# A graph-convolution kernel on eight cores: node degrees taken from the operator's last column, the first splits reordered, two low-part subtractions moved from GpSimd to VectorE

## The chip, the cores and the metric

The kernel runs on 8 cores of one Trainium2 chip, and they share no work: every core takes 16 of the 128 graphs and does all of the work on them, with no exchange between cores. The time is that of the slowest core, in microseconds (us) of the device. On each core five engines run their own instruction streams and meet only through semaphores: TensorE (PE in the profile; its weight loads are PEld), VectorE (DVE), ScalarE (ACT), GpSimd (POOL) and SyncE (SP, which issues all DMAs here).

## The reference

For each graph (128 nodes, 512 features) with an adjacency matrix `adj`:

```python
H  = (adj != 0);  w = adj[0]                      # w: first row, a weight per hyperedge
D  = 1 / (H @ w)      (0 where the sum is 0)      # per node
Be = 1 / H.sum(over nodes)                        # per hyperedge
conv(x, W, b) = D * (H @ (Be * (H.T @ (x @ W.T)))) + b
h   = layer_norm(relu(conv(x, W1, b1)), gamma, beta)      # 1024 wide
y   = conv(h, W2, b2) + x                                 # 512 wide
out = layer_norm(x + y)                                   # no scale, no shift
```

Everything is float32. `D H Be H.T` is one 128x128 matrix per graph, the operator G.

## The kernel before, in words

A core works through 4 batches of 4 graphs. In a batch it forms G for the four graphs, multiplies it with x (`aggregate_x`, into the PSUM banks `p_at`), multiplies by W1 in eight tiles of 128 hidden rows (`hidden`, into `p_main`; ReLU in ScalarE's `relu`), multiplies by W2 graph by graph (`project`), normalises, multiplies by G again (`aggregate_y`) and adds the residual.

**Split operands.** The large products run on float32r operands, so each operand is split in a high part (a copy rounded to float32r, made by ScalarE) and a low part (original minus high part, made by VectorE). A product is three matmuls: high*high, low*high, high*low. `w1h`/`w1l`, `w2h`/`w2l`, `ath`/`atl` (G times x), `rh`/`rl` (the ReLU result), `yh`/`yl` and `gth`/`gtl` (G itself, for `aggregate_y`) are such pairs. Two low parts are made by GpSimd instead: that of the third quarter of W1 (L1015, once) and `gtl` (L1023, once in each batch).

**The operator.** VectorE's `edge_scales(b)` makes H (`ht_sb`), copies w into column 128 of `beht_w`, and scales H by Be into columns 0 to 127. TensorE's `operator(b)` multiplies the two: `S` lies in columns 0 to 127 of each graph, and in column 128 the sum H @ w, from which `scale_operator(b)` on VectorE takes D and scales the first two graphs; ScalarE scales the other two. In batch 0 column 128 is not computed with S. `first_degrees` computes it ahead, in four matmuls of one column each, into `p_at[0]`. TensorE then transposes (`transpose_operator`) and ScalarE copies the result out (`copy_gt`).

**The start (batch 0).** TensorE's order is written out at L482 to L491. `keep_warm(n)` issues n matmuls on a tile of ones whose results nobody reads; each float32 matmul is two passes on the engine, and the trace counts the passes (n=8 is x16). SP loads in this order on one queue: the adjacency of batch 0, the first half of x and of W1's first quarter, the second halves, W1's quarters 1, 2 and 3 (0.5 MB each), the first half of W2 (1 MB), the adjacency of batch 1; the second half of W2 (1 MB) is issued when the low parts of W1's quarters 0 and 1 are done (L264, L265).

While TensorE forms G times x in four tiles and multiplies each at once by the first W1 quarter (`first_hidden`), ScalarE (L592 to L608) and VectorE (L882 to L897) split tiles of G times x and quarters of W1 in turns, in an order written by hand. After that ScalarE makes three tiles of `w2h`, and VectorE adds up gamma-weighted rows of W2 (`add_gamma`). Both need the first half of W2 to have landed.

**The rest of batch 0.** VectorE makes, for each of the eight hidden tiles, `rl` (L910) and running sums (L764 to L776), and between these the low parts of W2, two weighted sums over W2, and in `edge_scales(1)` (after tile 2) and `scale_operator(1)` (after tile 5) the operator of the next batch. TensorE's hidden tile ht needs the ReLU result of tile ht-3 on ScalarE (`r_ready`), since there are three `p_main` banks. Batches 1 to 3 are the same without the W2 work.

**Who waits for the low parts that move.** `w1l` of quarter 2 is needed by TensorE at hidden tile 4 of batch 0. `gtl` is needed by the first `aggregate_y` of its batch (L430), and by ScalarE's `copy_gt` of the next batch (L541), which overwrites `gt`. `gth` is made by ScalarE after the ReLU of tile 2 (L615).

## Time and profile before

| | us |
|---|---|
| median of 3 runs | 241.83 (241.5 to 242.82) |
| profiled execution, its own time | 241.51 |
| its span, slowest core (core 4) | 240.0 |
| spans of the eight cores | 237.8, 237.8, 237.5, 239.9, 240.0, 239.8, 237.4, 238.5 |
| PE busy on core 4 | 224.8 (94%) |
| DVE busy | 182.9 (76%) |
| ACT busy | 111.5 (46%) |
| POOL busy | 32.3 (13%) |

The span goes from the first to the last instruction of a core; the time of a run is 1.51 us more than the span of the slowest core in this execution. Busy times are averages over stages that differ much: batch 0 (up to about 78 us) holds nearly all of the loading and splitting. The rows below are of two cores: core 4, the longest, and core 6, the shortest.

### The profile page before, as it was taken

To read this page: it belongs to the slowest core of one execution; us is meant where nothing else is said; L and a number is where in the kernel's file an instruction comes from. 1 tells how busy PE (TensorE), PEld (TensorE's weight loads), DVE (VectorE), ACT (ScalarE), POOL (GpSimd) and SP (SyncE) were. 2 spreads that over 40 slices of the span, in tenths; PEclk is the share of its full clock that TensorE was granted. 3 is DMA by queue.
4 is the path that set the end of the run, shared out by engine and by line. 5 is a ranking of instruction groups with operands and counts; after the bars stand their busy time and mean duration, and the time that the engine had idled before them with its cause. 6 is when DMAs were issued, how large, how long until landed. Compare 5 with 4: busy or idle time off the path is not lost.

```text
span 240.0 us, 3851 instructions; the slowest of 8 cores (237.4 to 240.0 us)
## 1 busy us (share of the span) xinstructions
PE 224.8 (94%) x1073; PEld 186.1 (78%) x1073; DVE 182.9 (76%) x369; ACT 111.5 (46%) x189; POOL 32.3 (13%) x47
## 2 busy tenths in 40 slices
PE   7999995699988999999999999999999999999980
PEld 7988774488867888888888888888888888888770
DVE  4357999998889769994975589984875479657782
ACT  2268957631241587741223678621232877601121
POOL 1004020000202314000010331001011150001022
PEclk9999999979999999999999999999999999999996
DMA  5994701320000002900500004000000004000012
GB/s 144 296 325 153 94 0 44 96 82 1 0 3 0 0 0 52 309 38 0 164 15 0 0 3 175 1 1 3 0 1 0 3 0 175 1 3 0 0 67 110
DMA packets 6180, 14.15 MB, mean 59 GB/s; under 512 B 528, under 2 KB 528, under 8 KB 5776
## 3 DMA queue, kind: packets, MB, share of 16 engines
q1 hardware_dynamic: 6160, 13.91, 18.8%
q8 instruction: 9, 0.15, 0.3%
q14 instruction: 11, 0.09, 0.1%
HBM read 9.71 MB, written 4.19 MB: 58 GB/s over the span
## 4 chain that ended last, share of the span: by engine, by line
PE 67%; DVE 17%; issue 9%; ACT 4%; DVEq 1%; POOLq 0%; POOL 0%; ACTq 0%
PE p_main L347 10%; PE p_main L352 10%; PE p_main L348 10%; PE p_main L475 6%; PE p_main L477 6%; PE p_main L476 6%; PE p_at L339 4%; PE p_agg L293 3%; DVE w2l L719 2%; DVE wbb L739 2%; DVE ys L834 2%; DVE sums L767 2%; PE p_stat L476 2%; PE p_stat L475 2%; PE p_stat L477 2%
## 5 line engine op out<-in xcount | busy, mean ns | idle before, releaser
L347 PE MATMUL p_main<-ath,w1h 128*128 128x512 f32 x128 | 51.1, 399 | 1.1 <-ACT rr L580 0.9
L348 PE MATMUL p_main<-ath,w1l 128*128 128x512 f32 x128 | 50.5, 395 | 0.0
L352 PE MATMUL p_main<-atl,w1h 128*128 128x512 f32 x128 | 49.9, 395 | 0.0
L475 PE MATMUL p_main<-w2h,rh 128*128 128x512 f32 x96 | 39.7, 414 | 0.0
L477 PE MATMUL p_main<-w2h,rl 128*128 128x512 f32 x96 | 38.4, 399 | 0.0
L476 PE MATMUL p_main<-w2l,rh 128*128 128x512 f32 x96 | 38.3, 399 | 0.0
L910 DVE TENSOR_TENSOR rl<-rr,rh 128x512 fp32r<-128x512 f32 x32 | 22.2, 695 | 11.6 <-ACT rr L580 11.3
L347 PEld LDWEIGHTS p_main<-ath,w1h 128*128 128x128 f32 x128 | 24.1, 188 | 7.2 <-issue 1.6
L352 PEld LDWEIGHTS p_main<-atl,w1h 128*128 128x128 f32 x128 | 24.1, 188 | 5.7
L348 PEld LDWEIGHTS p_main<-ath,w1l 128*128 128x128 f32 x128 | 24.1, 188 | 5.5
L644 ACT ACTIVATE yh<-ys 128x512 fp32r<-128x512 f32 x15 | 9.5, 632 | 40.4 <-DVE ys L834 40.4
L575 ACT ACTIVATE rh<-p_main,vectors_sb 128x512 fp32r<-128x512 f32 x32 | 21.8, 680 | 8.5 <-PE p_main L352 8.4
L556 ACT ACTIVATE ath<-p_at 128x512 fp32r<-128x512 f32 x16 | 9.5, 596 | 29.1 <-PE p_at L339 29.1
L1007 POOL TENSOR_TENSOR small<-small,neghalf 128x1 f32<-128x1 f32 x16 | 11.4, 711 | 85.2 <-DVE small L880 85.2
L477 PEld LDWEIGHTS p_main<-w2h,rl 128*128 128x128 f32 x96 | 18.4, 191 | 4.4
L580 ACT ACTIVATE rr<-p_main,vectors_sb 128x512 f32<-128x512 f32 x32 | 21.7, 680 | 0.0
L584 ACT ACTIVATE rq<-rr 128x512 f32<-128x512 f32 x32 | 20.3, 633 | 2.9
L475 PEld LDWEIGHTS p_main<-w2h,rh 128*128 128x128 f32 x96 | 18.5, 193 | 3.9 <-issue 0.2
L476 PEld LDWEIGHTS p_main<-w2l,rh 128*128 128x128 f32 x96 | 18.6, 193 | 3.7
L588 ACT ACTIVATE t_sb<-t_sb,small 128x512 f32<-128x512 f32 x15 | 12.1, 810 | 15.6 <-POOL small L1010 15.6
L339 PEld LDWEIGHTS p_at<-gt,x_sb 128*128 128x128 f32 x128 | 16.4, 191 | 2.6 <-issue 1.5
L339 PE MATMUL p_at<-gt,x_sb 128*128 128x128 f32 x128 | 16.8, 275 | 1.1 <-DVE atl L714 1.1
(130 smaller groups left out, 355.2 us busy)
## 6 DMA issues: line engine op xcount, KB each, us to landing
x_sb<-x SPq DMA_DIRECT2D x3, 1024.0 KB, 6.6
out<-t_sb SPq DMA_DIRECT2D x3, 1024.0 KB, 4.1
adjt_sb<-adjt SPq DMA_DIRECT2D x4, 256.0 KB, 2.8
x_sb<-x SPq DMA_DIRECT2D x2, 512.0 KB, 6.2
resid<-w1t SPq DMA_DIRECT2D x2, 512.0 KB, 9.4
x_sb<-w2t SPq DMA_DIRECT2D x1, 1024.0 KB, 11.8
t_sb<-w2t SPq DMA_DIRECT2D x1, 1024.0 KB, 6.1
out<-t_sb SPq DMA_DIRECT2D x4, 256.0 KB, 2.5
```

What stands on the lines that cost most here:

```text
L339: last = pe.matmul(p_at[dt % 2][:, g * P:(g + 1) * P], x_ring[b % 2][:, dt, g], gt[:, g], start=True, stop=True)
L347: pe.matmul(p_main[ht % MAIN][:], w1h[:, dt, cols], ath[:, dt], start=dt == 0, stop=False)
L348: pe.matmul(p_main[ht % MAIN][:], w1l[:, dt, cols], ath[:, dt], start=False, stop=False)
L352: last = pe.matmul(p_main[ht % MAIN][:], w1h[:, dt, cols], atl[:, dt], start=False, stop=dt == DT - 1)
L475: pe.matmul(acc, rh[:, ht, rows], w2h[:, ht, piece.cols], start=ht == 0, stop=False)
L476: pe.matmul(acc, rh[:, ht, rows], w2l[:, ht, piece.cols], start=False, stop=False)
L477: last = pe.matmul(acc, rl[:, ht, rows], w2h[:, ht, piece.cols], start=False, stop=ht == HT - 1)
L575: act.activation(rh[:, ht], p_main[ht % MAIN][:], ACT.Relu, bias=bias).then_inc(rh_ready, 1)
L580: act.activation(rr[:, ht % RS], p_main[ht % MAIN][:], ACT.Relu, bias=bias).then_inc(r_ready, 1)
L584: act.activation(rq[:, ht % RS], rr[:, ht % RS], ACT.Square).then_inc(q_ready, 1)
L588: act.activation(t_sb[:, g], t_sb[:, g], ACT.Identity, bias=bias2[:, g:g + 1], scale=rstd2[:, g:g + 1]).then_inc(norm_ready, 1)
L910: dve.tensor_tensor(rl[:, ht], rr[:, ht % RS], rh[:, ht].bitcast(F32), ALU.subtract)\
```

## The change

Four edits. (1) `first_degrees` is gone. In batch 0, as in the others, `operator(0)` computes 129 columns, and `scale_operator(0)` reads D's sums from column 128 of each half. The dummy matmuls around it are 11 ahead of `operator(0)` and 5 behind it, where they were 8, 5 and 3. (2) ScalarE and VectorE take W1's quarter 1 ahead of the third tile of G times x, and quarter 2 ahead of the fourth. (3) The low part of W1's quarter 2 is made by VectorE. (4) `gtl` is made by VectorE in each batch, after the work on hidden tile 3. Waits that the moved work no longer needs are dropped.

```diff
--- before.py
+++ after.py
@@ -122,7 +122,6 @@
         stat4 = p_stat[:].rearrange("p (g c) -> p g c", g=GB)
 
         s_and_d = [acc[:, :HALF * (P + 1)].rearrange("p (g c) -> p g c", g=HALF) for acc in (p_prep, p_stat)]
-        first_d = p_at[0][:, :GB]
         halves = [slice(i * HALF, (i + 1) * HALF) for i in range(2)]
         gt_halves = prep4[:, :HALF], stat4[:, :HALF]
         p_fold = p_prep[:, :2 * GB * BLOCKS]
@@ -163,7 +162,7 @@
             sem(n) for n in ("ones_r_ready", "sum_high_ready", "sum_low_ready"))
         beta_steps, w2beta_done, wbb_ready = (sem(n) for n in ("beta_steps", "w2beta_done", "wbb_ready"))
 
-        first_d_done, s_done, gt_done, at_done = (sem(n) for n in ("first_d_done", "s_done", "gt_done", "at_done"))
+        s_done, gt_done, at_done = (sem(n) for n in ("s_done", "gt_done", "at_done"))
         z_done, y_done, stats_done, agg_done = (
             sem(n) for n in ("z_done", "y_done", "stats_done", "agg_done"))
 
@@ -292,14 +291,6 @@
                 for _ in range(n):
                     pe.matmul(p_agg[:, :P], ones[:], ones[:], start=True, stop=True)
 
-            def first_degrees():
-
-                pe.wait_ge(ht_ready, 1)
-                pe.wait_ge(w_ready, 1)
-                for g in range(GB):
-                    last = pe.matmul(first_d[:, g:g + 1], ht_sb[:, g], beht_w[:, g, P:], start=True, stop=True)
-                last.then_inc(first_d_done, 1)
-
             def operator(b):
 
                 pe.wait_ge(w_ready, b + 1)
@@ -311,8 +302,7 @@
                     pe.wait_ge(ready, b + 1)
                     for i in range(HALF):
                         g = half * HALF + i
-                        cols = slice(0, P if b == 0 else P + 1)
-                        last = pe.matmul(s_and_d[half][:, i, cols], ht_sb[:, g], beht_w[:, g, cols], start=True, stop=True)
+                        last = pe.matmul(s_and_d[half][:, i], ht_sb[:, g], beht_w[:, g], start=True, stop=True)
                     last.then_inc(s_done, 1)
 
             def transpose_operator(b):
@@ -324,8 +314,6 @@
                     last.then_inc(gt_done, 1)
 
             def aggregate_x(b, dt):
-                if b == 0 and dt == 0:
-                    pe.wait_ge(d_steps, D_STEPS)
                 if b == 0 and dt % HALF == 0:
                     pe.wait_ge(x_first_loaded[dt // HALF], 16)
                 elif b > 0 and dt == 0:
@@ -480,11 +468,9 @@
                     between_terms(b, i, ht, first, last_batch)
 
             pe.wait_ge(ones_ready, 1)
-            keep_warm(8)
-            first_degrees()
+            keep_warm(11)
+            operator(0)
             keep_warm(5)
-            operator(0)
-            keep_warm(3)
             pe.wait_ge(ident_ready, 1)
             transpose_operator(0)
             keep_warm(2)
@@ -597,10 +583,10 @@
             split_at(0, 0)
             split_at(0, 1)
             split_first_w1(1)
+            split_w1(1)
             split_at(0, 2)
-            split_w1(1)
+            split_w1(2)
             split_at(0, 3)
-            split_w1(2)
             split_w1(3)
             act.wait_ge(consts_loaded, 16)
             split_w2(0)
@@ -674,12 +660,8 @@
 
                 n = D_STEPS * b
                 for half, graphs in enumerate(halves):
-                    if b == 0:
-                        dsum = first_d[:, graphs]
-                        dve.wait_ge(first_d_done, 1)
-                    else:
-                        dsum = s_and_d[half][:, :, P]
-                        dve.wait_ge(s_done, 2 * b + half + 1)
+                    dsum = s_and_d[half][:, :, P]
+                    dve.wait_ge(s_done, 2 * b + half + 1)
                     dve.tensor_scalar(dsafe[:, graphs], dsum, TINY, None, ALU.max).then_inc(d_steps, 1)
                     dve.tensor_scalar(above[:, graphs], dsum, 0.0, None, ALU.is_gt).then_inc(d_steps, 1)
                     dve.wait_ge(d_steps, n + 3 * half + 1)
@@ -691,7 +673,6 @@
                 if b > 0:
 
                     dve.wait_ge(gt_done, 2 * b)
-                dve.wait_ge(s_done, 2 * b + 1)
                 for g in range(HALF):
                     last = dve.tensor_scalar(g_sb[:, g], s_and_d[0][:, g, :P], above[:, g:g + 1],
                                              drec[:, g:g + 1], ALU.mult, ALU.mult)
@@ -713,6 +694,10 @@
                 dve.wait_ge(ath_ready, DT * b + dt + 1)
                 dve.tensor_tensor(atl[:, dt], p_at[dt % 2][:], ath[:, dt].bitcast(F32), ALU.subtract)\
                    .then_inc(atl_ready, 1)
+
+            def split_gt(b):
+                dve.wait_ge(gth_ready, b + 1)
+                dve.tensor_tensor(gtl[:], gt[:], gth[:].bitcast(F32), ALU.subtract).then_inc(gtl_ready, 1)
 
             def split_w2(ht):
                 dve.wait_ge(w2h_ready, ht + 1)
@@ -888,8 +873,9 @@
             split_at(0, 0)
             split_at(0, 1)
             split_first_w1(1)
+            split_w1(1)
             split_at(0, 2)
-            split_w1(1)
+            split_w1(2)
             split_at(0, 3)
             split_w1(3)
             dve.wait_ge(consts_loaded, 16)
@@ -925,6 +911,8 @@
                             add_beta(beta_after.index(ht))
                     if ht == 2 and not last_batch:
                         edge_scales(b + 1)
+                    if ht == 3:
+                        split_gt(b)
                     if ht == 5 and not last_batch:
                         scale_operator(b + 1)
                     if ht in residual_after and not first:
@@ -1010,17 +998,11 @@
                 pool.tensor_scalar(bias2[:, g:g + 1], mean_var2[:, g, 0:1], rstd2[:, g:g + 1], -1.0,
                                    ALU.mult, ALU.mult).then_inc(bias2_ready, 1)
 
-            cols = slice(2 * W1_COLS, 3 * W1_COLS)
-            pool.wait_ge(w1h_ready[2], 1)
-            pool.tensor_tensor(w1l[:, :, cols], w1_stage[2], w1h[:, :, cols].bitcast(F32), ALU.subtract)\
-                .then_inc(w1l_ready[2], 1)
             pool.wait_ge(consts_ready, 1)
 
             def body(b, first, last_batch):
                 if not first:
                     root2(b - 1, GB - 1)
-                pool.wait_ge(gth_ready, b + 1)
-                pool.tensor_tensor(gtl[:], gt[:], gth[:].bitcast(F32), ALU.subtract).then_inc(gtl_ready, 1)
                 pool.wait_ge(var1_steps, VAR1_STEPS * (b + 1))
                 pool.tensor_tensor(rstd1, var1, neghalf[:], ALU.pow).then_inc(rstd1_ready, 1)
                 for g in range(GB if last_batch else GB - 1):
```

TensorE at the start, before. `p_agg` takes the dummy matmuls, `p_at0` the four one-column ones, `p_prep` and `p_stat` the two halves of S:

```order
L293 MATMUL p_agg<-ones 128x128 x8
L300 MATMUL p_at0<-beht_w,ht_sb 128x1 x4
L293 MATMUL p_agg<-ones 128x128 x5
L315 MATMUL p_prep<-beht_w,ht_sb 128x128 x2
L315 MATMUL p_stat<-beht_w,ht_sb 128x128 x2
L293 MATMUL p_agg<-ones 128x128 x3
L323 MATMUL p_prep<-ident,g_sb 128x128 x2
L323 MATMUL p_stat<-ident,g_sb 128x128 x2
```

The same place now:

```order
L292 MATMUL p_agg<-ones 128x128 x11
L305 MATMUL p_prep<-beht_w,ht_sb 128x129 x2
L305 MATMUL p_stat<-beht_w,ht_sb 128x129 x2
L292 MATMUL p_agg<-ones 128x128 x5
L313 MATMUL p_prep<-ident,g_sb 128x128 x2
L313 MATMUL p_stat<-ident,g_sb 128x128 x2
```

The one-column matmuls and the group of dummies behind them are gone; S stands right behind 11 dummies, one column wider.

VectorE at the splits of batch 0, before (`w1l` is a low part of W1, `atl` one of G times x, `centred` takes the gamma sum):

```order
L714 TENSOR_TENSOR atl<-p_at1,ath 128x512
L703 TENSOR_TENSOR w1l<-t_sb,w1h 128x2x256
L714 TENSOR_TENSOR atl<-p_at0,ath 128x512
L709 TENSOR_TENSOR w1l<-t_sb,w1h 128x4x256
L714 TENSOR_TENSOR atl<-p_at1,ath 128x512
L709 TENSOR_TENSOR w1l<-resid,w1h 128x4x256
L725 TENSOR_SCALAR centred<-x_sb1,vectors_sb 128x512
L729 SCALAR_TENSOR_TENSOR centred<-x_sb1,vectors_sb,centred 128x512 x3
```

and now:

```order
L695 TENSOR_TENSOR atl<-p_at1,ath 128x512
L684 TENSOR_TENSOR w1l<-t_sb,w1h 128x2x256
L690 TENSOR_TENSOR w1l<-t_sb,w1h 128x4x256
L695 TENSOR_TENSOR atl<-p_at0,ath 128x512
L690 TENSOR_TENSOR w1l<-resid,w1h 128x4x256
L695 TENSOR_TENSOR atl<-p_at1,ath 128x512
L690 TENSOR_TENSOR w1l<-resid,w1h 128x4x256
L710 TENSOR_SCALAR centred<-x_sb1,vectors_sb 128x512
L714 SCALAR_TENSOR_TENSOR centred<-x_sb1,vectors_sb,centred 128x512 x3
```

The third quarter is added (one more `w1l<-resid` row), and each whole quarter stands one tile of `atl` earlier. ScalarE's `w1h` rows move in the same way: before

```order
L556 ACTIVATE ath<-p_at0 128x512
L556 ACTIVATE ath<-p_at1 128x512
L561 ACTIVATE w1h<-t_sb 128x2x256
L556 ACTIVATE ath<-p_at0 128x512
L566 ACTIVATE w1h<-t_sb 128x4x256
L556 ACTIVATE ath<-p_at1 128x512
L566 ACTIVATE w1h<-resid 128x4x256 x2
```

and now

```order
L542 ACTIVATE ath<-p_at0 128x512
L542 ACTIVATE ath<-p_at1 128x512
L547 ACTIVATE w1h<-t_sb 128x2x256
L552 ACTIVATE w1h<-t_sb 128x4x256
L542 ACTIVATE ath<-p_at0 128x512
L552 ACTIVATE w1h<-resid 128x4x256
L542 ACTIVATE ath<-p_at1 128x512
L552 ACTIVATE w1h<-resid 128x4x256
```

ScalarE's number of rows is the same; one quarter stands ahead of each of the last two tiles.

VectorE in batch 0 after hidden tile 3, before (`rl` is the row of the next hidden tile):

```order
L910 TENSOR_TENSOR rl<-rr,rh 128x512
L767 TENSOR_TENSOR sums<-sums,rr 128x512
L776 TENSOR_TENSOR sums<-sums,rq 128x512
L719 SCALAR_TENSOR_TENSOR w2l<-t_sb,vectors_sb,w2h 128x512
L739 SCALAR_TENSOR_TENSOR wbb<-x_sb1,vectors_sb,wbb 128x512
L910 TENSOR_TENSOR rl<-rr,rh 128x512
L767 TENSOR_TENSOR sums<-sums,rr 128x512
```

and now, with `gtl` in front of that `rl`:

```order
L896 TENSOR_TENSOR rl<-rr,rh 128x512
L752 TENSOR_TENSOR sums<-sums,rr 128x512
L761 TENSOR_TENSOR sums<-sums,rq 128x512
L704 SCALAR_TENSOR_TENSOR w2l<-t_sb,vectors_sb,w2h 128x512
L724 SCALAR_TENSOR_TENSOR wbb<-x_sb1,vectors_sb,wbb 128x512
L700 TENSOR_TENSOR gtl<-gt,gth 128x512
L896 TENSOR_TENSOR rl<-rr,rh 128x512
L752 TENSOR_TENSOR sums<-sums,rr 128x512
```

In batches 1 to 3 `gtl` stands at the same place.

## Rows read from the trace of the kernel before

**Rows 1.** Cores: span and mean granted TensorE clock.

```profile
core 4: 240.0 us, clock 0.984
...
core 6: 237.4 us, clock 0.984
```

**Rows 2.** Waits of PE, core 4: engine line waited for: total, times, longest.

```profile
PE p_prep L323 <- DVE g_sb L696: 1.9, 1, 1.9
```

**Rows 3.** Windows, core 4: stretch, length, busy PE PEld DVE ACT POOL, clock, DMA.

```profile
36.00:48.00 12.00, 7.27 (x35) 5.52 (x35) 11.46 (x29) 8.17 (x16) 0.00 (x0) 1.00 0.25 70
...
48.00:60.00 12.00, 12.00 (x56) 10.05 (x56) 11.27 (x20) 3.29 (x7) 0.00 (x0) 0.86 0.11 42
...
78.00:222.00 144.00, 144.00 (x669) 118.29 (x668) 108.47 (x218) 70.44 (x119) 21.20 (x28) 1.00 0.11 39
```

**Rows 4.** Timeline, core 4, start: start, us, engine, line, operation, [idle before].

```profile
1.47 3.75 PE L293 MATMUL p_agg<-ones 128*128 128x128 f32 x16 [1.47 <-DVE ones L882]
...
6.58 2.48 PE L293 MATMUL p_agg<-ones 128*128 128x128 f32 x10
...
10.03 0.73 DVE L696 TENSOR_SCALAR g_sb<-p_prep,small 128x128 f32<-128x128 f32 x2 [2.14 <-PE p_prep L315]
```

**Rows 5.** Timeline, core 6, the start.

```profile
5.78 1.36 PE L293 MATMUL p_agg<-ones 128*128 128x128 f32 x10
...
7.70 0.73 DVE L696 TENSOR_SCALAR g_sb<-p_prep,small 128x128 f32<-128x128 f32 x2 [0.15 <-PE p_prep L315]
```

**Rows 6.** Timeline, core 4, splits of W1 and what follows.

```profile
16.86 0.60 ACT L556 ACTIVATE ath<-p_at 128x512 fp32r<-128x512 f32 x1 [1.35 <-PE p_at L339]
...
18.51 1.23 DVE L709 TENSOR_TENSOR w1l<-t_sb,w1h 128x1024 fp32r<-128x1024 f32 x1 [0.25 <-ACT w1h L566]
...
19.63 2.00 ACT L566 ACTIVATE w1h<-resid 128x1024 fp32r<-128x1024 f32 x2
...
21.73 2.58 DVE L709 TENSOR_TENSOR w1l<-resid,w1h 128x1024 fp32r<-128x1024 f32 x1 [1.20 <-ACT w1h L566]
...
24.24 0.47 DVE L725 TENSOR_SCALAR centred<-x_sb,vectors_sb 128x512 f32<-128x512 f32 x1
...
27.20 0.69 DVE L910 TENSOR_TENSOR rl<-rr,rh 128x512 fp32r<-128x512 f32 x1
```

**Rows 7.** Timeline, core 6, ACT from the landing of W2.

```profile
21.02 1.95 ACT L570 ACTIVATE w2h<-x_sb,vectors_sb 128x512 fp32r<-128x512 f32 x3 [2.04 <-DMA x_sb<-w2t]
```

**Rows 8.** Timeline, core 6, DVE from the same place.

```profile
21.58 0.47 DVE L725 TENSOR_SCALAR centred<-x_sb,vectors_sb 128x512 f32<-128x512 f32 x1
...
24.54 0.69 DVE L910 TENSOR_TENSOR rl<-rr,rh 128x512 fp32r<-128x512 f32 x1
...
32.20 1.28 DVE L661 COPY beht_w<-adjt_sb 128x4 f32<-128x4 f32 x1
```

**Rows 9.** Timeline, core 6, PE in batch 0.

```profile
24.26 0.47 PE L347 MATMUL p_main<-ath,w1h 128*128 128x512 f32 x1 [2.29 <-ACT rr L580]
...
74.78 0.47 PE L432 MATMUL p_agg<-yh,gth 128*128 128x512 f32 x1 [0.73 <-DVE t_sb L865]
```

**Rows 10.** One line (L248, SP), core 6: the two loads of W2.

```profile
L248 SPq DMA_DIRECT2D x_sb<-w2t x1: 697/697/697, 6.9 to 6.9; - x1
...
DMA to landing us min/median/max: 9.5/11.8/14.0
```

**Rows 11.** Timeline, core 4, DVE beside POOL's gtl.

```profile
30.73 2.44 DVE L719 SCALAR_TENSOR_TENSOR w2l<-x_sb,vectors_sb,w2h 128x512 fp32r<-128x512 f32 x2
...
35.90 0.16 DVE L661 COPY beht_w<-adjt_sb 128x4 f32<-128x4 f32 x1
```

**Rows 12.** Timeline, core 4, DVE in batch 1.

```profile
101.83 0.16 DVE L683 TENSOR_SCALAR small<-p_stat 128x2 f32<-128x2 f32 x1
...
102.54 0.73 DVE L696 TENSOR_SCALAR g_sb<-p_prep,small 128x128 f32<-128x128 f32 x2
```

**Rows 13.** Timeline, core 4, PE in batch 1.

```profile
103.80 0.38 PE L323 MATMUL p_prep<-ident,g_sb 128*128 128x128 f32 x2
```

## The prediction, on record before the changed kernel ran

> **What bounds the kernel now.** I read the spans of the cores first [rows 1]: 237.4 us on core 6, 240.0 on core 4, at the same mean clock. The run ends with the slowest, so two questions are asked: what makes core 4 long, and how far can it come down before another core sets the end.
>
> From 78 to 222 us TensorE on core 4 is busy for all of the 144 us [rows 3]; nothing in the diff takes TensorE work from there. In batch 0 it does idle: 4.7 of the 12 us from 36 to 48 [rows 3], 1.9 of them for the operator that VectorE scales (`g_sb`) [rows 2]. VectorE is busy for 11.46 of the same 12. The same holds on core 6, where TensorE at 74.78 still waits 0.73 us for VectorE [rows 9]. So batch 0 goes at VectorE's pace, and the end of a core follows the moment at which VectorE's long run of work begins, its first `rl`: 27.20 on core 4 [rows 6], 24.54 on core 6 [rows 8]. The difference, 2.66, is the difference of the spans, 2.6. What stands ahead of that `rl`, and what lengthens the run behind it, is what the change is worth.
>
> **Why core 4 starts late.** TensorE's passes over the dummy tiles take 3.75 us for 16 on core 4, 0.234 each, and still 2.48 for ten at 6.58 [rows 4]; on core 6 ten at 5.78 take 1.36 [rows 5]. `g_sb` starts at 10.03 on core 4 and 7.70 on core 6 [rows 4, 5]. The profile's granted clock reads full on both, so I go by the durations: core 4 works at the slow pace some four microseconds longer, and its one-column matmuls lie just before.
>
> **Edit 1, D from S.** Between the start at 1.47 and S stand now 22 passes of dummies; 22 x 0.234 = 5.2, so S begins at 6.6. Its 8 passes take 1.9 at that pace (half that if the engine has sped up), and end by 8.5. D's last sums then pass through VectorE: from L683 of the second half to L696 it is 0.71 in batch 1 [rows 12]. `g_sb` starts at 9.3 instead of 10.03: -0.7 on core 4. If TensorE speeds up where it does on core 6, -1.7 instead. I take -0.7; the two ends are kept. The wider S (129 columns) adds 4 columns in all, under 0.01 us. The new wait of `scale_operator(0)` on S has only this chain behind it. The five dummies behind S run beside VectorE's work; at the slow pace they last to 10.8 (8.5 + 10 x 0.234), 0.8 after `g_sb` is done, and could eat the 0.7 (three dummies at this place cost a part of it already). The bounds of this edit are 0 and -1.7.
>
> Here a rule bears on the one choice I make. The Trainium skill, page TensorE: Matmul & The Clock Gate, section Part 1: The HAM clock gate, says that the chip does not count matmuls, and that where the engine speeds up varies from run to run with the point at which its work begins. By it the late cores of this trace are chance, and taking the one-column matmuls away need not cure them. The sum below stands in either case, as it is made with -0.7.
>
> **Edit 2, the order of the splits.** ScalarE idles 1.35 us before the third `ath`, waiting for TensorE [rows 6]. W1's quarter 1 takes it half of 2.00, i.e. 1.0, and now falls into that gap. All later splits of W1 come 1.0 earlier: -1.0 for the last `w1h`, for which VectorE waits before its last `w1l` (1.20 idle at 21.73) [rows 6]. VectorE now waits for that quarter ahead of the third `atl`: ScalarE has it at 16.6, 1.23 of subtraction [rows 6] ends at 17.8, and the third `atl` starts some 0.3 later than before. TensorE reads it behind four matmuls of high parts, which hides that; without this cover it would cost 0.3.
>
> **Edit 3, W1's third low part.** VectorE's last `w1l` takes 2.58 us on core 4 beside GpSimd's, where the same shape alone takes 1.23 [rows 6]. With GpSimd silent: -1.35. The added subtraction (1.23) lies between the third and fourth `atl`, in time in which VectorE waits for ScalarE (it waits 1.20 before its last one): 0, and +1.2 if that cover were gone.
>
> So VectorE can start the gamma sums at 24.24 - 0.7 - 1.0 - 1.35 = 21.2 on core 4 and, by the last two terms alone, at 21.58 - 2.35 = 19.2 on core 6 [rows 6, 8].
>
> **What is late next.** These sums, and ScalarE's `w2h`, need the first half of W2. On core 6 it is issued at 6.9 and lands 14.0 later, at 20.9 [rows 10]; ScalarE already waits 2.04 us for it and starts at 21.02 [rows 7]. From there to the first ReLU result that TensorE takes at 24.26 [rows 9] it is 3.2 us, all on ScalarE, and unchanged. VectorE needs that result for its first `rl`, so on core 6 it starts at 24.3 instead of 24.54, and the next ones hang on ScalarE likewise: I count -0.2. On core 4 nothing of this binds: 21.2 + 2.96 (24.24 to 27.20) = 24.2, -3.0 [rows 6].
>
> **Edit 4, gtl on VectorE.** GpSimd's `gtl` costs VectorE time as well: two `w2l` beside it take 2.44 on core 4 [rows 11], where an instruction of this size takes 0.7 elsewhere (`rl`, 0.69 [rows 8]), so about 1.0 too much; on core 6 a small copy takes 1.28 instead of 0.16 (1.12) [rows 8, 11]. The subtraction on VectorE has the length of `rl`, 0.69, and adds about 0.61 in a run of back-to-back work. Its operand is made after ReLU tile 2, its place is behind tile 3, so it waits for nothing. Net -0.4 on core 4, -0.5 on core 6. Bounds: +0.6 (no relief) and -1.1 (hidden).
>
> In batches 1 to 3 this is covered by TensorE's own work. The tightest place is batch 1, where `g_sb` is done at 103.27 and TensorE takes it at 103.80 [rows 12, 13], 0.5 of room. If the relief failed there, 0.1 would be lost.
>
> **The sum.** Core 4: 240.0 - 3.0 - 0.4 = 236.6. Core 6: 237.4 - 0.2 - 0.5 = 236.7. The two meet: the early cores are held by the landing of W2, the late ones lose their delay. Slowest span 236.7, plus the 1.5 that lies around a span (241.51 - 240.0) gives 238.2; the profiled run is 0.3 below the median of the runs shown, of which I add a part: 238.3.
>
> **Rivals.**
> A, TensorE becomes the bound. It now reaches its waits in batch 0 earlier and waits longer; on core 6 2.29 us before the first ReLU result [rows 9], with edit 1 about a microsecond more. The granted clock on core 4 averages 0.86 over the 12 us from 48 on, behind the idle stretch [rows 3], so 0.14 x 12 = 1.7 us of work are lost there. One such fall more costs 1.7 again, in the end only if the 4.7 us of idle time [rows 3] don't take it. For: the pauses are longer. Against: that room. Time: 238.3 + 1.7 = 240.0.
> B, the landing of W2 on the worst core is what counts, and in the run of the changed kernel it is 2.5 us later than on core 6 here: 240.8, within 0.5% of before. For: the forecast makes every core hang on it, and one execution doesn't tell how it varies. Against: these loads are issued as before.
> C, better than forecast: TensorE speeds up early everywhere and W2 lands by 20 us: core 6 ends 1 us earlier, 237.1.
> D, slower. The second half of W2 waits for the low parts of W1's first two quarters, which are now ready about 2.5 us earlier, so this load is issued near 15 us, while the first half is under way. If the two share the bandwidth from there, the first half is stretched by up to what the second needs for itself, 5.7 us (issued at 17.2, landed 9.5 later, 26.7, less 20.9) [rows 10]. W2's first half then lands at up to 26.6, and every core ends up to 5.7 later: 243.9. From a landing at 24.4 on this beats the whole gain. For: the second half already overlaps on core 6 (issued at 17.2), a core whose first half is late. Against: on core 6 they land one after the other, 5.7 apart.
> On this, the Trainium skill, page DMA: Bandwidth & Descriptors, section Queues, rings and completion order, says that on each DMA engine descriptors are consumed in ring order. Both halves are on SP's queue, so by it D gives nothing, and I hold D low.
> E, the change doesn't do what it says, as the gap on ScalarE is filled by W1's quarter 1 landing late: +1 on the first splits, which the wait for W2 swallows on the early cores; 238.3 again.
>
> **How the numbers follow.** Forecast with E 0.66; A 0.11; B 0.10; C 0.08; D 0.05. 0.5% is 1.2 us, about what a measurement of this kernel can tell from no change: faster is below 240.6, slower above 243.0. The forecast and C are faster, A mostly (0.08), B for a third (0.03): 0.85. Same: the rest of A and B, and D where it ends below 243.0 (0.02): 0.12. Slower: 0.03. The range reaches from 236.4 (C, with edit 1 at its lower bound) to 240.9, which takes in A and B. The likeliest case alone is 237.3 to 239.5.
>
> **What would show it.** Right: `g_sb` of batch 0 at 9.3 or earlier on the latest core; ScalarE waiting for `w2t` on most cores; the last `w1l` at 1.23 and no `w2l` pair above 1.5; the first `rl` between 24 and 24.5 on every core; spans within about 1 us of each other; TensorE full from batch 1 on. Wrong: W2's first half landing beyond 22; a new wait of TensorE for `atl` around 19 us or for `g_sb` in batches 1 and 2; a stretch of low clock between 24 and 60 us with no idle time after it.

## The result: 239.07 us against 242.0

The changed kernel takes 239.07 us (median of 4 runs, 238.63 to 239.56), the kernel before on the same chip 242.0. The ratio is 0.9877, with a 95% interval from 0.9852 to 0.9902: 1.2% faster. Forecast were 238.3, with a range from 236.4 to 240.9. The profiled execution took 238.95, 1.55 more than its slowest span (before 1.51 more).

The spans, by core, answer to [rows 1]:

```profile
core 0: 237.3 us, clock 0.996
...
core 3: 235.5 us, clock 0.995
core 4: 236.7 us, clock 0.983
core 5: 237.4 us, clock 0.994
core 6: 237.3 us, clock 0.985
```

No core at 240 is left. Core 4 lost 3.3 us and core 6 lost 0.1: the two have met within 0.6 us, at 236.7 and 237.3, where 236.6 and 236.7 were forecast. The eight spans lie between 235.5 and 237.4.

The start on core 5, now the longest, in the timeline (start, us, engine, line, operation, idle time before it and what ended that); it answers to [rows 4, 6]:

```profile
8.11 1.28 PE L292 MATMUL p_agg<-ones 128*128 128x128 f32 x10
...
8.99 0.72 DVE L677 TENSOR_SCALAR g_sb<-p_prep,small 128x128 f32<-128x128 f32 x2
...
19.82 1.22 DVE L690 TENSOR_TENSOR w1l<-resid,w1h 128x1024 fp32r<-128x1024 f32 x1 [0.66 <-ACT w1h L552]
...
20.85 1.96 ACT L556 ACTIVATE w2h<-x_sb,vectors_sb 128x512 fp32r<-128x512 f32 x3 [1.53 <-DMA x_sb<-w2t]
...
20.97 0.48 DVE L710 TENSOR_SCALAR centred<-x_sb,vectors_sb 128x512 f32<-128x512 f32 x1
...
24.05 0.69 DVE L896 TENSOR_TENSOR rl<-rr,rh 128x512 fp32r<-128x512 f32 x1
...
31.89 0.16 DVE L647 COPY beht_w<-adjt_sb 128x4 f32<-128x4 f32 x1
```

Ten dummy passes behind S take 1.28 where core 4 took 2.48, `g_sb` starts at 8.99 and not at 10.03, the last `w1l` takes 1.22 and not 2.58, and the copy beside what was GpSimd's `gtl` takes 0.16. ScalarE waits for W2 on all eight cores (0.46 to 2.33 us). On core 6 the landing holds VectorE too; this answers to [rows 7, 8]:

```profile
21.55 1.95 ACT L556 ACTIVATE w2h<-x_sb,vectors_sb 128x512 fp32r<-128x512 f32 x3 [2.21 <-DMA x_sb<-w2t]
...
21.56 0.49 DVE L710 TENSOR_SCALAR centred<-x_sb,vectors_sb 128x512 f32<-128x512 f32 x1 [0.49 <-DMA x_sb<-w2t]
```

TensorE's waits in the rest of batch 0 on core 5, of the same view; they answer to [rows 2, 9]:

```profile
24.10 0.47 PE L335 MATMUL p_main<-ath,w1h 128*128 128x512 f32 x1 [0.84 <-ACT rr L566]
...
44.36 0.41 PE L313 MATMUL p_prep<-ident,g_sb 128*128 128x128 f32 x2 [2.32 <-DVE g_sb L677]
...
64.69 1.13 PE L327 MATMUL p_at<-gt,x_sb 128*128 128x128 f32 x8 [1.06 <-DVE atl L695]
...
74.38 0.47 PE L420 MATMUL p_agg<-yh,gth 128*128 128x512 f32 x1 [0.70 <-DVE t_sb L850]
```

And the windows of core 5 (stretch, length, busy time of PE, PEld, DVE, ACT and POOL, granted clock, DMA share), which answer to [rows 3]:

```profile
36.00:48.00 12.00, 9.08 (x41) 6.54 (x40) 11.82 (x27) 7.79 (x15) 0.00 (x0) 1.00 0.29 89
48.00:60.00 12.00, 11.67 (x59) 9.57 (x60) 10.47 (x21) 1.24 (x3) 1.37 (x1) 1.00 0.00 1
78.00:222.00 144.00, 143.51 (x667) 117.62 (x666) 107.19 (x219) 69.35 (x116) 17.47 (x25) 1.00 0.12 39
```

VectorE is still busy for 11.82 of the 12 us from 36 on. In the rows shown TensorE waits for it three times (`g_sb`, `atl`, `t_sb`) and for ScalarE once. From 78 to 222 us TensorE is full but for 0.49 us. So each core's time can be cut into stretches that end at the same instruction in each kernel, which the experiments use throughout: to the first `rl`; from there to batch 1's `g_sb` on VectorE; to the first product of `yh` and `gth`; to TensorE's last product (the start of its last row in the timeline); to the end of VectorE's last instruction (3.66 in all of them); and what is left, the landing of the last store. Means over the eight cores, in us, with the landing of W2's first half ahead (issue plus time to landing; starts from the timelines):

| kernel | W2 lands | first `rl` | to `g_sb` | to `yh` | to last product | last store | slowest span |
|---|---|---|---|---|---|---|---|
| before | 19.89 | 25.78 | 19.76 | 24.03 | 162.41 | 2.94 | 240.0 |
| after | 20.43 | 23.88 | 19.40 | 24.26 | 162.44 | 2.96 | 237.4 |
| b1_d_from_s | 19.68 | 25.34 | 19.70 | 23.93 | 162.43 | 3.24 | 238.9 |
| b23_splits | 19.77 | 24.18 | 19.80 | 24.26 | 162.43 | 2.99 | 238.3 |
| b4_gtl | 19.80 | 25.45 | 19.36 | 24.29 | 162.44 | 3.04 | 239.5 |
| a_gtlpool | 19.77 | 23.48 | 19.71 | 23.98 | 162.42 | 3.64 | 237.5 |
| a_shift | 20.21 | 23.71 | 19.36 | 24.02 | 162.43 | 2.82 | 236.9 |
| v5_late_order | 19.68 | 23.52 | 19.34 | 22.96 | 162.85 | 3.52 | 236.8 |
| v3_gamma_pe | 20.24 | 21.18 | 20.18 | 23.98 | 162.43 | 3.37 | 235.4 |
| v6_gamma_order | 20.31 | 21.63 | 20.19 | 22.72 | 162.86 | 3.29 | 236.1 |

Against before, the change gained 1.90 to the first `rl` in the mean of the cores (3.0 to 4.0 on the three late ones, 0.5 to 2.0 on the others but core 6, which lost 0.2), gained 0.36 in the next stretch and lost 0.23 in the one behind it.

### The profile page after: what moved, and what is told of

Read it like the earlier page. It is cut to its first block, busy times and chain, and to the rows that moved or that the text cites. A ratio compares the mean times of both kernels' runs of the same rounds, so it can differ in the third digit from the quotient of the medians.

```text
span 237.3 us, 3828 instructions; the slowest of 8 cores (235.5 to 237.4 us)
## 1 busy us (share of the span) xinstructions
PE 221.2 (93%) x1065; PEld 182.6 (77%) x1065; DVE 181.5 (76%) x374; ACT 111.5 (47%) x189; POOL 25.2 (11%) x42
## 4 chain that ended last, share of the span: by engine, by line
PE 61%; DVE 16%; issue 9%; DMA 6%; ACT 3%; SPq 2%; DVEq 1%; POOLq 0%; POOL 0%; ACTq 0%
PE p_main L336 9%; PE p_main L335 9%; PE p_main L340 9%; DMA x_sb<-w2t 6%; PE p_main L463 6%; PE p_main L465 6%; PE p_main L464 6%; PE p_at L327 3%; DVE w2l L704 2%; DVE ys L819 2%; PE p_stat L464 2%; PE p_stat L465 2%; PE p_stat L463 2%; DVE rl L896 1%; DVE sums L752 1%
## 5 line engine op out<-in xcount | busy, mean ns | idle before, releaser
L566 ACT ACTIVATE rr<-p_main,vectors_sb 128x512 f32<-128x512 f32 x32 | 21.7, 679 | 0.0
L995 POOL TENSOR_TENSOR small<-small,neghalf 128x1 f32<-128x1 f32 x16 | 12.1, 755 | 84.3 <-DVE small L865 84.3
```

The source lines that it names most:

```text
L566: act.activation(rr[:, ht % RS], p_main[ht % MAIN][:], ACT.Relu, bias=bias).then_inc(r_ready, 1)
```

## The experiments

Ratios are to the kernel before on the same chip, with the 95% interval. The runs were made on several chips, so two kernels are compared by their ratios, or by stretches of their traces.

**Edit 1 alone** (b1_d_from_s). Edits 2 to 4 are left as in the kernel before:

```diff
-            keep_warm(8)
-            first_degrees()
-            keep_warm(5)
+            keep_warm(11)
             operator(0)
-            keep_warm(3)
+            keep_warm(5)
```

> The kernel before with edit 1 alone (D's sums from S's last column, 11 dummy matmuls ahead of it and 5 behind). Theory: the late cores lose their late start, about 0.7 to 1.7 us each, and the early ones gain at most 0.3, so the slowest core, and the time, come down by 1 to 1.5 us (ratio 0.994 to 0.996), and no core's first g_sb starts later than about 9.3. Rival (where TensorE speeds up is chance, not the one-column matmuls): some cores still work at 0.23 us a pass until about 9.6, their g_sb starts near 9.3, and the time comes down by 0.7 us at most (0.997).

Measured 240.72 us, ratio 0.9949 [0.9928, 0.9970]. Core 4 in the timeline:

```profile
7.53 1.28 PE L292 MATMUL p_agg<-ones 128*128 128x128 f32 x10
...
8.41 0.73 DVE L677 TENSOR_SCALAR g_sb<-p_prep,small 128x128 f32<-128x128 f32 x2
...
20.23 2.58 DVE L690 TENSOR_TENSOR w1l<-resid,w1h 128x1024 fp32r<-128x1024 f32 x1 [1.20 <-ACT w1h L552]
```

TensorE is fast behind S on every core (1.28 for ten passes), and `g_sb` lies between 8.1 and 8.7, where three cores had 10.0 before. On those three the edit gives 1.5 to 1.9 us, near the far end of its bounds and not the 0.7 taken. On the others `g_sb` comes no earlier (8.2 to 8.7 against 7.7 to 8.5).

The edit has a price on these early cores, which the forecast left out. In the kernel before, VectorE takes D while TensorE makes S, and `g_sb` waits only 0.15 us for S on core 6 [rows 5]. Now D's instructions stand behind S. Core 6, before and after the change:

```profile
4.21 0.43 DVE L660 TENSOR_SCALAR ht_sb<-adjt_sb 128x512 f32<-128x512 f32 x1 [1.32 <-DMA adjt_sb<-adjt]
```

```profile
4.67 0.43 DVE L646 TENSOR_SCALAR ht_sb<-adjt_sb 128x512 f32<-128x512 f32 x1 [1.79 <-DMA adjt_sb<-adjt]
...
7.97 0.16 DVE L665 TENSOR_SCALAR small<-p_prep 128x2 f32<-128x2 f32 x1 [0.94 <-PE p_prep L305]
...
9.03 0.73 DVE L677 TENSOR_SCALAR g_sb<-p_prep,small 128x128 f32<-128x128 f32 x2
```

From `ht_sb` to `g_sb` it is 3.49 us before and 4.36 now, 0.87 more; the other 0.46 of the 1.33 by which `g_sb` is later there comes from the adjacency's landing. In b1_d_from_s it is 4.36 or 4.37 on seven cores and 4.74 on one, against 3.48 to 3.67 on four of the five early cores before.

**Edits 2 and 3 alone** (b23_splits), the diff of both as in the change.

> The kernel before with edits 2 and 3 alone (order of the first splits; W1's third low part on VectorE). Theory: VectorE's last w1l takes 1.23 us instead of 2.58 and begins 1.0 earlier, so a late core starts its gamma sums near 21.9 instead of 24.2 and ends 2.3 us earlier; an early core is held by the landing of W2 and gains 0.2. The slowest falls by about 2.3 us (ratio 0.990 to 0.992). Rival (TensorE, not VectorE, sets the pace of batch 0): below 1 us (0.996 or more).

Measured 240.49 us, ratio 0.9937 [0.9914, 0.9960]. Core 4 is late here, as in [rows 4, 6], so the two kernels can be laid side by side:

```profile
6.58 2.48 PE L293 MATMUL p_agg<-ones 128*128 128x128 f32 x10
...
18.38 1.23 DVE L709 TENSOR_TENSOR w1l<-resid,w1h 128x1024 fp32r<-128x1024 f32 x1
...
20.65 1.22 DVE L709 TENSOR_TENSOR w1l<-resid,w1h 128x1024 fp32r<-128x1024 f32 x1 [0.25 <-ACT w1h L566]
21.79 0.48 DVE L725 TENSOR_SCALAR centred<-x_sb,vectors_sb 128x512 f32<-128x512 f32 x1
...
24.76 0.69 DVE L911 TENSOR_TENSOR rl<-rr,rh 128x512 fp32r<-128x512 f32 x1
```

From the same `g_sb` at 10.03 the last `w1l` starts at 20.65 instead of 21.73 (1.08; forecast 1.0) and takes 1.22 instead of 2.58 (1.36; forecast 1.35); the added subtraction at 18.38 stands in time that VectorE had waited. The first `rl` moves from 27.20 to 24.76, and the core's span from 240.0 to 237.7, as expected. The time falls by less than expected, 1.5 us by the ratio instead of 2.3: the slowest core is now another one, core 7, with 238.3.

**Edit 4 alone** (b4_gtl), the diff as in the change.

> The kernel before with edit 4 alone (gtl on VectorE in each batch). Theory: 1.0 us of contention goes from VectorE's run in batch 0 and 0.6 comes in, so every core ends 0.4 to 0.5 us earlier (ratio 0.998). Rival 1 (no relief): 0.6 us later (1.0025). Rival 2 (the subtraction is covered): 1.1 us earlier (0.9955). In all three batches 1 to 3 change nothing: TensorE stays busy from 78 to 222.

Measured 241.52 us, ratio 0.9997 [0.9978, 1.0016]: nothing. By the table it gains 0.40 up to batch 1's `g_sb` (19.36 against 19.76), as forecast, and then loses 0.26 of it before `yh`.

**Edit 4 taken out of the whole** (a_gtlpool): `gtl` back in GpSimd's body, with its wait for `gth`, and `split_gt` gone from VectorE's.

> The kernel after, with gt's low part left with GpSimd in both batches as in the kernel before: edit 4 taken back out of the whole. By the forecast edit 4 is worth 0.4 us (range a loss of 0.6 to a gain of 1.1), so this kernel would take 239.5 us. By the run of edit 4 alone and by the times of the later stages of the kernel after it is worth nothing at the end: within 0.3 us of 239.1. Third theory (VectorE's own 0.68 us is a cost where VectorE is full until 65 us and saves nothing): 238.6, and TensorE's wait at L327 near 65 us, 1.06 to 1.10 in the kernel after, is 0.3 or more shorter here. In either case VectorE's instructions beside GpSimd's subtraction (near 30 us) are 0.2 to 1.3 us longer than in the kernel after, and the second batch's g_sb comes 0.3 to 0.4 us later after the first rl (19.7 instead of 19.3 to 19.4).

Measured 239.06 us, ratio 0.9893 [0.9877, 0.9909]; the whole change took 239.07. The same trade again: 0.31 lost up to `g_sb`, 0.28 won back behind it. On core 5 the small copy beside GpSimd's subtraction is the 1.28 of [rows 8]:

```profile
31.34 1.28 DVE L647 COPY beht_w<-adjt_sb 128x4 f32<-128x4 f32 x1
```

So two things had to be told apart: does `gtl` itself cost VectorE something later, or is it something that comes with it? b23_splits answers half of it: its `gtl` is made by GpSimd, and it has the long stretch (24.26) all the same. What the kernels with 24.26 share is a pause, here on core 5 of the kernel after:

```profile
51.09 0.71 DVE L714 SCALAR_TENSOR_TENSOR centred<-t_sb,vectors_sb,centred 128x512 f32<-128x512 f32 x1
...
52.27 2.47 DVE L714 SCALAR_TENSOR_TENSOR centred<-t_sb,vectors_sb,centred 128x512 f32<-128x512 f32 x3 [0.47 <-DVE centred L714]
```

Four gamma steps run back to back in before, b1 and a_gtlpool. In after, b23, b4, v5, v7, a_onecol, a_w2line and a_w2split VectorE stops for 0.46 to 0.49 us behind the first, on all eight cores, and the row names only VectorE's own step.

**The pause** (a_shift). One instruction that has nothing to do with it leaves VectorE's stream, 49 us earlier:

```diff
-            dve.memset(neghalf[:], -0.5).then_inc(consts_ready, 1)
...
+            pool.memset(neghalf[:], -0.5).then_inc(consts_ready, 1)
             pool.wait_ge(consts_ready, 1)
```

> The kernel after, with VectorE's second memset (128 by 4, of neghalf, before 2 us) given to GpSimd: nothing else changes, so that every later VectorE instruction stands one place earlier in its stream. In the profiles of the kernel before, of edit 1 alone and of a_gtlpool VectorE's second string of gamma steps (L714, four of them from 51.1 to 52.8 us) runs without a pause; it is the 81st or 82nd of VectorE's instructions there. In all kernels in which the string starts at the 83rd or later (edits 2 and 3, edit 4, after, v5_late_order and others) it has a pause of 0.46 to 0.49 us behind its first step, on every core, for which the trace names no other engine and no load. Theory C (the pause hangs on the place in the instruction stream): the string, now the 82nd, runs without it, the stretch from the second batch's g_sb to the first product of yh and gth shrinks from 24.26 us to 23.9 to 24.0 on every core, and with it all that follows: 0.3 us less in the span from the first rl to the last product, 238.8 us. Theory G (the pause belongs to the work, such as gtl or W1's third low part by VectorE): it stays, 24.26, and the time is that of the kernel after within 0.2 us.

Core 5 in the timeline:

```profile
50.98 3.28 DVE L714 SCALAR_TENSOR_TENSOR centred<-t_sb,vectors_sb,centred 128x512 f32<-128x512 f32 x4
```

The string runs through, and the stretch falls from 24.26 to 24.02 in the mean (23.88 to 24.20 by core). Theory C holds: the pause hangs on where an instruction stands in VectorE's stream, not on what it does. The time, 238.72 us with a ratio of 0.9882 [0.9861, 0.9903], does not tell this gain from none.

The places named in the expectation have to be counted otherwise. By VectorE's working instructions alone the string begins at the same place, the 89th, in a_gtlpool and a_shift, which have no pause, and in b23 and b4, which have it. The trace also records VectorE's waits on semaphores. With these the string begins at record 182 (b1), 184 (before, a_gtlpool) or 185 (a_shift) where it runs through, and at 186 wherever it has the pause.

The stop itself has not gone either; it is covered. In the kernels with the pause VectorE stands still between records 187 and 188: on core 5 of after record 187 is a wait, at 51.84 us, and record 188 the second gamma step, at 52.27. In a_shift record 187 is the gamma step itself, which runs from 51.79 to 52.55, and record 188, a wait, comes 0.40 us after its start, while the engine works. In v3_gamma_pe and v6_gamma_order below, which have no such string, another instruction is record 188 and has the pause, 0.47 to 0.48 us, near 55 on core 5. The trace's DMA records show a packet of instructions, 8 KB, that starts 0.3 to 1.0 us after record 188 on every core of all the kernels. That fits a step from one block of instructions to the next, but what VectorE does in the pause no row shows.

**The one-column matmuls** (a_onecol). The kernel after, with three of the eleven dummies replaced by the four one-column matmuls, whose result nobody reads:

```diff
-            keep_warm(11)
+            keep_warm(8)
+            one_column()
             operator(0)
```

> The changed kernel with 8 dummies ahead and then four one-column matmuls again, whose results nobody reads; D still comes from S. If the one-column matmuls keep TensorE at its slow pace, some cores show dummies or S at 0.21 to 0.23 us a pass until 9 us or later again, and g_sb near 9.3 or 10 there; if the late start was chance, the cores look as with 11 dummies (g_sb between 8.2 and 9.0, set by the adjacency's landing). In the time both expect little, within 0.3 us, since the landing of W2's first half (20 to 21.5) holds the cores afterwards.

Measured 239.76 us, ratio 0.9914 [0.9884, 0.9944]. By the ratios that is 0.9 us more than the kernel after, outside the 0.3 expected, but the two intervals overlap. Core 2:

```profile
8.44 2.34 PE L292 MATMUL p_agg<-ones 128*128 128x128 f32 x10
...
9.37 0.72 DVE L685 TENSOR_SCALAR g_sb<-p_prep,small 128x128 f32<-128x128 f32 x2
```

Four cores of eight are slow behind S again (1.79 to 2.34 us). Over all profiled executions, 15 of 32 cores of the four kernels with one-column matmuls took 1.79 to 2.48 us for these ten passes, and 1 of 80 cores in the ten without them. That one is core 6 of a_shift:

```profile
8.97 2.28 PE L292 MATMUL p_agg<-ones 128*128 128x128 f32 x10
```

So which core is late differs from run to run, as the page TensorE: Matmul & The Clock Gate of the Trainium skill has it (Part 1: The HAM clock gate, where the point of speeding up differs from run to run). How often it happens is not chance: the edit moved it from about one core in two to one in eighty. That it is the one-column matmuls is not shown by itself. a_onecol has three dummies fewer as well: its eight end by 5.2 us and S starts at 6.4 to 7.0, where the eleven of b1_d_from_s end at 5.5 to 6.5. A kernel with eight dummies and no one-column matmuls was not run. And in the kernels before, b23 and b4 the ten passes lie ahead of S, not behind it.

**W2's second half issued later** (a_w2line):

```diff
             sp.wait_ge(w1l_ready[1], 1)
+            sp.wait_ge(w2_loaded[0], 16)
             load_w2(1)
```

> The kernel after, but the load of W2's second half is issued only when the first half has landed, 18.9 to 21.5 us by the cores instead of 15.7 to 16.5. In the kernel after the first half lands at 20.4 in the mean (0.5 to 0.6 later than forecast, and the second half is issued some 1.5 to 3.5 us earlier than before). Theory M (the early issue of the second half takes from the first half's transfer): the first half lands 0.4 to 0.6 earlier, the waits of VectorE's first gamma step (0.35 to 0.61 us on cores 0, 2 and 6) go, those cores' spans shrink by 0.4, core 5 keeps its 237.4, the time falls by 0 to 0.3 us. Theory N (the first half is behind what was issued ahead of it, and the second half stands in line behind it): the first half lands as in the kernel after within 0.2 on the mean of the cores; the second half lands 0 to 4 us later than it did, the fifth split of W2 (27.36 on core 5, 0.19 of wait there) waits by as much, and the time is the same to 1 us longer.

Measured 239.26 us, ratio 0.9911 [0.9895, 0.9926]. The first half lands at 19.40 in the mean; in the kernels that issue the second half at 15.5 to 17.9 (all cores but one) it is 19.6 to 20.4, in before, b1 and b4, which issue it at 17.0 to 19.8, 19.7 to 19.9. That is 1.0 earlier than in the kernel after, more than either theory says, but only 0.2 below the lowest mean of the others. There may be a few tenths in it, not the microseconds of rival D. The second half costs more: on two cores it lands at 28.4 and 28.6, and ScalarE waits, on core 7 for

```profile
28.68 0.72 ACT L557 ACTIVATE w2h<-t_sb,vectors_sb 128x512 fp32r<-128x512 f32 x1 [2.74 <-DMA t_sb<-w2t]
```

which lengthens the stretch to `g_sb` there to 21.21. The order of issue is right as the change has it. In every trace with the first half in one load it lands ahead of the second, by 3.3 us or more. That on each DMA engine descriptors are consumed in ring order (the Trainium skill, DMA: Bandwidth & Descriptors, Queues, rings and completion order) agrees with that order of landing.

**W2's first half in two loads** (a_w2split), the split of `load_w2(0)` at two of its four row blocks, each with a count of its own.

> The kernel after, with W2's first half loaded as two transfers of two row blocks each, with a count of its own each. Theory L (the landing of the first half holds ScalarE on every core, 0.46 to 2.33 us, and VectorE on cores 0, 2 and 6, 0.35 to 0.61): the first two blocks land 1 to 1.9 us earlier, ScalarE's first w2h starts at 19.5 to 19.9 on cores 0, 2 and 6, the wait of VectorE's first gamma step goes there, their first subtraction of the ReLU starts 0.4 to 0.6 earlier (24.1 on core 0 instead of 24.60), spans of 236.7 there; core 5, whose VectorE waits for no load, keeps 237.4; the time falls by 0 to 0.4 us. Rival (half a megabyte more or less in the queue lands when the whole does): nothing moves by more than 0.2 us.

Measured 238.99 us, ratio 0.9894 [0.9878, 0.9910]. ScalarE's first `w2h` starts at 18.6 to 20.2 and, but for 0.97 on core 2 and 0.18 on core 7, without a wait. The first `rl` lies at 23.3 to 24.3, 23.73 in the mean (after 23.88): the landing is off the path, and the time is that of the kernel after. What holds the first `rl` on most cores is the gamma string, which VectorE begins when its last `w1l` is done.

**VectorE's late order** (v5_late_order). The wait for `atl` at 64.69 is for a subtraction whose operands are ready at 50.7, and that stands behind three residuals:

```diff
                     add_beta(7)
-                    residual(b, 0)
+                    split_at(b + 1, 0)
                     split_sum(1)
-                    residual(b, 1)
+                    residual(b, 0)
                 centre(b, of_batch[0])
-                residual(b, 2 if first else 3)
+                residual(b, 1 if first else 3)
```

Besides, the centring of graph 1 goes ahead of graph 0's `yl`, and the last two residuals later.

> The kernel after, with VectorE's order between 58 and 80 us changed and nothing else: the low part of the second batch's first aggregated tile (L695, at 63.86 on core 5) moves ahead of the second column sum's low part, in the place of a residual; centre of the second graph goes ahead of the low part of y of the first; the residuals of graphs 1 to 3 each come later, the last one at the end of the batch. Theory V (VectorE's order holds TensorE there, L327 waits 1.06 us at 64.69 for L695 and L420 0.70 at 74.38 for L850): the wait at 64.69 falls below 0.2, that at 74.38 stays between 0.4 and 1.5, and the spans are 0.6 to 1.0 us shorter on all cores: 238.2 us. Rival (the wait only moves to 74.38, because VectorE is full from 62 to 78 us, 16.6 of 18 us busy): 0 to 0.3 us shorter.

Measured 238.10 us, ratio 0.9852 [0.9834, 0.9869]. TensorE on core 5:

```profile
43.62 0.53 PE L313 MATMUL p_prep<-ident,g_sb 128*128 128x128 f32 x2 [2.40 <-DVE g_sb L677]
72.76 0.47 PE L420 MATMUL p_agg<-yh,gth 128*128 128x512 f32 x1 [1.13 <-DVE t_sb L850]
```

The wait at 64.69 is gone (the stretch to `yh` falls by 1.30), and 0.43 of it comes back at the next wait for VectorE, 1.13 instead of 0.70. 0.9 us is left in these stretches, as theory V has it; by the ratios to before it is 0.6 us against the kernel after, with intervals that overlap.

**The first ReLU ahead of W2** (v7_relu_first): v5_late_order with the ReLU of tile 0 ahead of `w2h` on ScalarE, and its `rl` ahead of the gamma string on VectorE.

> v5_late_order with the first ReLU of ScalarE ahead of its splits of W2 and VectorE's subtraction of it ahead of gamma's steps; every instruction stays. Theory L (W2's landing holds the start of VectorE's long run): VectorE fills its wait of 0 to 0.6 us and ScalarE's of 0.2 to 2.3 us; the second batch's g_sb comes 0 to 0.6 us earlier, most on the cores with late landings, and the time is 0.2 to 0.5 us under v5_late_order (238.1). Rival (VectorE has no gap before gamma on most cores, 19.3 to 20.9 by its own subtraction, so the order is free): the same within 0.2 us. Third (the splits of W2 move later on ScalarE and TensorE waits for them near 47 us): 0.3 us slower.

Measured 238.86 us, ratio 0.9858 [0.9832, 0.9883], against 0.9852 for v5_late_order: no gain. The first `rl` comes 2.3 us earlier (21.23 in the mean), and batch 1's `g_sb` 0.6 later (43.46 against 42.86). VectorE on core 5:

```profile
21.37 0.69 DVE L891 TENSOR_TENSOR rl<-rr,rh 128x512 fp32r<-128x512 f32 x1 [0.64 <-ACT rr L566]
21.98 0.48 DVE L709 TENSOR_SCALAR centred<-x_sb,vectors_sb 128x512 f32<-128x512 f32 x1
```

There was no gap to fill: VectorE waits 0.64 for ScalarE and begins the gamma string at 21.98 instead of 20.44. An early `rl` says nothing by itself; the sum of work behind it does.

**Gamma's sum by TensorE** (v3_gamma_pe). VectorE's eight steps become products with the tile of ones, which TensorE makes anyway for the sum over rows, and the split of the gamma sum goes from VectorE too. ScalarE's first ReLU goes ahead of its splits of W2, as in v7_relu_first. Part of the edit:

```diff
+                    if i == 0 and first:
+                        if ht == 0:
+                            pe.wait_ge(ones_r_ready, 1)
+                        pe.matmul(p_agg[:], ones_r[:], w2h[:, ht], start=ht == 0, stop=False)
+                        col = pe.matmul(p_agg[:], ones_r[:], w2l[:, ht], start=False, stop=ht == HT - 1)
```

> The kernel after, with the sum gamma*W2 over the hidden units taken by TensorE (16 products of the ones with w2h and w2l, beside the first graph's second layer) instead of by VectorE's eight steps, and with ScalarE's first ReLU ahead of its first splits of W2. VectorE loses some 5.2 us of work before 58 us, TensorE gets 14 more products of 0.23 us, 3.2 us. Theory V (VectorE sets the pace from 21 to 75 us; TensorE waits there for g_sb 2.4, for rr 0 to 1.6, for w2l and rl 0.8, for atl 1.06 and for t_sb 0.7): the first subtraction of the ReLU starts at 21.5 to 22.0 instead of 23.1 to 24.7, the wait for g_sb falls below 0.5, that for atl near 65 us goes, and the time falls by 1 to 3 us, to 236 to 238. Theory P (TensorE's own work is what the time follows, rival A of the forecast): the 3.2 us of products stand on the path, the waits only shrink by as much, and the time is within 0.5 us of the kernel after or longer.

Measured 237.17 us, ratio 0.9785 [0.9763, 0.9808]. From 20 to 70 us one wait of TensorE's is left on core 5; below it the window from 36 on:

```profile
62.11 1.13 PE L326 MATMUL p_at<-gt,x_sb 128*128 128x128 f32 x8 [1.04 <-DVE atl L688]
```

```profile
36.00:48.00 12.00, 11.98 (x58) 9.59 (x57) 11.82 (x26) 6.13 (x13) 0.00 (x0) 1.00 0.27 89
```

TensorE gets 14 products more, and the slowest core ends 2.0 us earlier: `g_sb` comes at 41.36 in the mean instead of 43.28. The early ReLU alone brings nothing (v7_relu_first), so it is VectorE's work that is worth it: batch 0 goes at VectorE's pace.

**Both** (v6_gamma_order).

> Both at once: gamma's sum by TensorE with the early ReLU, and VectorE's later order as in v5_late_order (which measured 238.1, 0.4 % less than the kernel after). If VectorE's run is what holds TensorE in both places, the two gains overlap at the wait near 65 us (1.06) and this kernel takes 0.3 to 1.0 us less than v3_gamma_pe. If TensorE is the bound of the first batch once gamma is gone, it takes the same as v3_gamma_pe within 0.3 us.

Measured 236.31 us, ratio 0.9741 [0.9718, 0.9764], the fastest version: 2.6% under the kernel before, 1.4% under the kernel after by the two ratios. On seven cores the first `rl` is at 20.9 to 21.7; core 6 sets the time of the profiled execution, 237.59 and the longest of the seven (its span is 236.1), as W1 lands late there:

```profile
13.30 0.63 ACT L543 ACTIVATE w1h<-t_sb 128x512 fp32r<-128x512 f32 x1 [2.79 <-DMA t_sb<-w1t]
```

## Why the forecast held, step by step

- **The bound** (a core's end follows its first `rl`). Held: behind the first `rl` before, after and the kernels of single edits agree within 0.5 us (206.1 to 206.5) up to the last product. v3_gamma_pe shows the cause.
- **Edit 1, -0.7 on core 4.** Under-sized: 1.5 to 1.9 where the core was late (b1_d_from_s). I reckoned S at the slow pace; TensorE is fast behind S, which was the other end of the bounds. It didn't show in the time, as W2 and the early cores bind next. On core 6 the sum gave this edit nothing, and there the step missed: D behind S costs 0.87 us on an early core. With the later adjacency and an edit 2 of 0.6 instead of 1.0 there (from `g_sb` to the last `w1l` 10.81 after 11.39), VectorE was ready for the gamma sums at 21.1 and not at 19.2. That W2 landed at 21.5 and hid this is luck.
- **Edits 2 and 3, -1.0 and -1.35.** Held on core 4, 1.08 and 1.36 (b23_splits).
- **What is late next, W2's landing.** The mechanism held on cores 0, 2 and 6, where VectorE waits for it (0.61, 0.35 and 0.49), but its size was read from one core of one execution: 20.9. In the run of the change core 6 had 21.5 and its first `rl` at 24.74, against 24.3 forecast. On the others VectorE came there when W2 was down. Over the kernels the landing lies between 18.1 and 22.6. a_w2split takes it off the path and gains nothing, so it is only one of two limits that lie close together; the other is VectorE's own string.
- **Edit 4, -0.4 to -0.5.** This step failed. The relief is there (0.3 to 0.4), but the sum left out that a further instruction moves the later ones along VectorE's stream. The pause that came with it, 0.47 us on VectorE, is worth 0.24 of the 0.28 given back (a_shift). It is no property of `gtl`: edits 2 and 3 alone have the pause, edits 1 to 3 together (a_gtlpool) have none, as edit 1 takes two waits out of VectorE's stream, and all four have it again.
- **The sum.** 236.7 for the slowest span, 237.4 measured on core 5: its first `rl` at 24.05 is 0.25 earlier than forecast for core 6; from there to the last product it took 206.17, 0.17 more than core 6 of before, where 0.5 less was counted, 0.67; and its last store landed 3.5 us after VectorE's last instruction, where core 6 of before had 3.2, 0.3. Together 0.7 more. That the misses came to so little is in part luck: the landings of the last store alone differ by 1.4 us.
- **Rivals.** A (TensorE as the bound) fell: core 4's granted clock drops to 0.86 in the window from 36 on, core 5's stays at 1.00, and both take 19.44 and 24.27 or 24.26 us for the next two stretches. B was not seen: the latest landing in the run of the change is 21.5, against the 23.4 that it needs. D's microseconds were not seen; that the first half landed 0.5 later in the mean than before, and 1.0 earlier in a_w2line, leaves room for a part of one. C's pace came (every core speeds up early), its landing by 20 us only on three cores. E fell: ScalarE waits for no load of W1 on any core.
- **The signs.** Seen: `g_sb` at 9.03 at the latest, ScalarE waiting for W2 on all cores, the last `w1l` at 1.22, TensorE full from batch 1 on. Not seen: a first `rl` between 24 and 24.5 on every core (23.1 to 24.7, and only two cores within) and spans within about 1 us (1.9).

## What to carry to other kernels

When all cores do the same work and end at different times, lay the earliest beside the latest and find the first instruction at which they differ; once that delay is gone, the next limit is what the early cores already had. An engine that is busy for 11.8 of 12 us pays for reordering only where another engine waits for one of its results behind work that nobody waits for (v5), and for taking work away (v3), even if the work goes to an engine that is busier on average. An edit in one place should be timed in the whole and out of the whole: edit 4 gained in its own stretch and nothing at the end. An edit that helps the late cores has to be followed on the early ones as well: edit 1 took a delay from three cores and put one on the others, where D had been made beside S.
